# A two-layer graph network: sorted tiles taken in pairs across units, the node normalisation inside the edge loop, and the last nodes in half blocks

### What does this kernel compute?

```python
# first layer: a relational sum, residual, layernorm
x_transformed = einsum('ni,rio->rno', x, weight)              # 8 x 12500 x 128
out = segment_sum(x_transformed[edge_type, dst], src, 12500) + bias
x = layernorm(x + out)
# second layer
h = relu(group_norm(concat([x[src], edge_attr]) @ W1a + b1a))  # 212500 x 256, 8 groups
h = relu(group_norm(h @ W1b + b1b))                            # 212500 x 128
agg = segment_sum(h, dst) / maximum(count(dst), 1)
g = relu(group_norm(concat([x, agg]) @ W2a + b2a))             # 12500 x 256
x = layernorm(x + g @ W2b + b2b)
```

### What does the change do?

The first layer takes the sorted tiles in another order: two neighbouring tiles of each unit in turn, over the 13 units, then the next two (`by_unit`, `by_pair`). The two tiles of a pair share one window of 256 columns and are summed in PSUM, so there are two additions into `acc` a step instead of four. As all units advance together, a block of 128 nodes is finished some steps after its first edges; each finished block is normalised, transposed and multiplied with W1a and W2a (with their biases) in the edge loop, and `phase_nodes1` and the table of transposes fall away. The copy of the gather's indices moves from VectorE to ScalarE, and the products of the attributes have one PSUM buffer and four output buffers. The second layer sums into one table instead of two (`K1`). W2b and its bias are centred once, in place of the mean in the last stage, which now runs as 28 half blocks of 4 and 3 tiles, with two buffers between steps that stand one half block apart, and adds the ready products of x from a table `ux`.

```diff
-K1 = 2
+K1 = 1
-SPAN = 192
+SPAN = 256
+PAIRS = 2
+COVER = 10
...
@@ phase_edges0
+    NODE = DEEP * (COVER + 1)
+    SQUARE, VAR, SCALE, SAVE_X1, KEEP_T, KEEP_A, SAVE_A = NODE + 3, NODE + 4, NODE + 5, NODE + 8, NODE + 10, NODE + 15, NODE + 17
...
+        def tile_at(slot, at, lag):
+            i = at(lag, DEEP) if slot == lag % DEEP else None
+            return None if isinstance(i, int) and i >= Y_TILES else i
...
+        def copy_node(act, i):
+            if had(i, 1):
+                act.wait_ge(centred, i)
+            nc.scalar.copy(node[:], k.acc[:, bass.ds(i * P, P)]).then_inc(node_ready, 1)
...
+        def scale_node(dve, i):
+            dve.wait_ge(sd_ready, i + 1)
+            nc.vector.reciprocal(rs[:], sd[:]).then_inc(reciprocal, 1)
+            dve.wait_ge(reciprocal, i + 1)
+            if had(i, 1):
+                dve.wait_ge(turned, i)
+                dve.wait_ge(x1_out, i * 16)
+            nc.vector.tensor_scalar(x1[:], ps_s, rs[:, 0:1], None, ALU.mult).then_inc(x1_ready, 1)
...
+        def multiply_node(pe, i):
+            pe.wait_ge(xT_ready, i + 1)
+            if had(i, 1):
+                pe.wait_ge(xa_kept, i)
+            both = ps_xa[:].rearrange("p l h -> p (l h)")
+            nc.tensor.matmul(both, k.ones3[:], k.a_rows[:].rearrange("i l h -> i (l h)"), start=True, stop=False)
+            nc.tensor.matmul(both, xT[:], k.wa_x[:].rearrange("p l h -> p (l h)"), start=False, stop=True).then_inc(xa_ready, 1)
...
@@ vector_steps
-                for slot, at in spans(dve, SUM):
+                for slot, at in spans(dve, SCALE):
                     if (q := at(0)) is not None:
-                        if had(q, DEEP):
-                            dve.wait_ge(gathered[slot], uses(q - DEEP, slot, 16 * QT, DEEP))
-                        nc.vector.tensor_copy(y_idx[:, slot, :], k.y_rows[:, bass.ds(q * QT, QT)]).then_inc(y_ready, 1)
                         if had(q, DEEP):
                             dve.wait_ge(spans_ready, q - (DEEP - 1))
                         nc.vector.tensor_tensor(picks[:, slot], k.iota[:].unsqueeze(1).broadcast_to((P, QT, SPAN)),
                                                 spread(k.src_rel[:, bass.ds(q * QT, QT)], P, SPAN), ALU.is_equal).then_inc(picks_ready, 1)
                     if (q := at(SUM)) is not None:
+                        firsts = [dve.value_load(k.src_first[0:1, bass.ds(q * PAIRS + j, 1)], min_val=0, max_val=NODES) for j in range(PAIRS)]
                         dve.wait_ge(spans_ready, q + 1)
-                        for j in range(QT):
-                            first = dve.value_load(k.src_first[0:1, bass.ds(q * QT + j, 1)], min_val=0, max_val=NODES)
+                        for j in range(PAIRS):
...
-                            nc.vector.tensor_tensor(span, ps_span[:, at_slot(slot, SUM), j, 0:SPAN], span, ALU.add).then_inc(added_up, 1)
+                            nc.vector.tensor_tensor(span, ps_span[:, at_slot(slot, SUM), j * SPAN:(j + 1) * SPAN], span, ALU.add).then_inc(added_up, 1)
+                    if (i := tile_at(slot, at, VAR)) is not None:
+                        sum_squares(dve, i)
+                    if (i := tile_at(slot, at, SCALE)) is not None:
+                        scale_node(dve, i)
...
@@ scalar_steps
+                for slot, at in spans(act, KEEP_A):
+                    if (q := at(0)) is not None:
+                        if had(q, DEEP):
+                            act.wait_ge(gathered[slot], uses(q - DEEP, slot, 16 * QT, DEEP))
+                        nc.scalar.copy(y_idx[:, slot, :], k.y_rows[:, bass.ds(q * QT, QT)]).then_inc(y_ready, 1)
+                    if (q := at(KEEP)) is not None:
+                        keep_products(act, at_slot(slot, KEEP, DEEP), q)
+                    if (i := tile_at(slot, at, NODE)) is not None:
+                        covered = PAIRS * DEEP * (i + COVER)
+                        act.wait_ge(added_up, min(covered, PAIRS * Q) if isinstance(i, int) else covered)
+                        copy_node(act, i)
...
-def phase_nodes1(nc, k):
...
@@ phase_nodes2
-    LOAD, MEAN, HIDDEN, OUT, LAST, STORE = 0, 1, 2, 3, 4, 5
+    PARTS = ((0, 4), (4, NB))
+    CHUNKS = len(PARTS) * BLOCKS
+    TURN, HIDDEN, ROOT, BACK, OUT, LAST, STORE = 0, 1, 2, 3, 4, 5, 6
...
-                        nc.tensor.matmul(psU[:, j, :], k.ones3[:], k.b2a_row[:], start=True, stop=False)
-                        nc.tensor.matmul(psU[:, j, :], xT[:, s, j, :], k.w2a_x[:], start=False, stop=False)
-                        last = nc.tensor.matmul(psU[:, j, :], aggT[:, j, :], k.w2a_g[:], start=False, stop=True)
+                    for j in range(after - first):
+                        last = nc.tensor.matmul(psU[:, c % RING, j, :], aggT[:, c % RING, j, :], k.w2a_g[:], start=True, stop=True)
...
+                    for j in range(n):
+                        last = nc.vector.scalar_tensor_tensor(out=u[:, c % RING, j], in0=psU[:, c % RING, j], scalar=cnt[:, c % RING, j:j + 1],
+                                                              in1=ux[:, slot, first + j], op0=ALU.mult, op1=ALU.add)
```

More of the change, by code:

```diff
@@ L250, in _, with tables @@
         def _(pe):
-            def tables(x):
-                for t in y_tiles_at(x):
+            def tables(tiles):
+                for t in tiles:
                     slot = t % RING
@@ L468, in _ @@
             at = 0
[L469 to L473, removed]
+            both = [(k.wa_x[:, 0, :], P, G), (k.w1a_e[:], P, G), (k.w1b_c[:, 0, :], P, G), (k.w1b_c[:, 1, :], P, G), (k.wa_x[:, 1, :], P, G),
+                    (k.w2a_g[:], P, G), (k.w2b_c[:, 0, :], P, 1), (k.w2b_c[:, 1, :], P, 1)] + [(row[n][:], 1, rows[n][2]) for n in rows]
+            for w, parts, groups in both:
+                v = w.rearrange("p (g k) -> p g k", g=groups)
+                m = mean[0:parts, 0:groups]
                 nc.vector.tensor_reduce(m, v, AX.X, ALU.add).then_inc(centred, 1)
@@ L543, in phase_edges0 @@
         ea = sb("e0_ea", [P, RING, QE], FP32)
[L544 to L548, removed]
+        edge_a = sb("e0_edge_a", [P, DEEP, QT * H], FP32)
+        node, square, x1, xT = (sb(f"e0_{n}", [P, P], FP32) for n in ("node", "square", "x1", "xT"))
+        xa = sb("e0_xa", [P, 2, H], FP32)
+        ss, sd, rs = (sb(f"e0_{n}", [P, 1], FP32) for n in ("ss", "sd", "rs"))
+        ps_span = ctx.enter_context(nc.psum_tensor("e0_ps_span", [P, RING, BANK], FP32))
+        ps_a = ctx.enter_context(nc.psum_tensor("e0_ps_a", [P, QT * H], FP32))
+        ps_node = ctx.enter_context(nc.psum_tensor("e0_ps_node", [P, RING, BANK], FP32))
+        ps_xa = ctx.enter_context(nc.psum_tensor("e0_ps_xa", [P, 2, H], FP32))
+        ps = ps_span[:].rearrange("p r (j c) -> p r j c", c=C)
+        ps_s, ps_t, ps_rows = ps_node[:, 0, 0:P], ps_node[:, 1, 0:P], ps_span[:, :, 0:P]
         y_ready, picks_ready, spans_ready, added_up = sem("e0_y_idx_ready"), sem("e0_picks"), sem("e0_spans"), sem("e0_added_up")
@@ L575, in multiply_attributes @@
             pe.wait_ge(ea_in[slot], uses(q, slot, 16))
[L576 to L577 removed]
+            if had(q, 1):
+                pe.wait_ge(a_kept, q)
             for j in range(QT):
[L579 removed]
+                last = nc.tensor.matmul(ps_a[:, j * H:(j + 1) * H], ea[:, slot, j * P:(j + 1) * P], k.w1a_e[:], start=True, stop=True)
             last.then_inc(a_ready, 1)
@@ L583, in keep_products @@
             act.wait_ge(a_ready, q + 1)
[L584 to L590, removed]
+            if had(q, DEEP):
+                act.wait_ge(a_stored[slot], uses(q - DEEP, slot, 16, DEEP))
+            nc.scalar.copy(edge_a[:, slot, :], ps_a[:]).then_inc(a_kept, 1)
@@ new lines, in copy_node, with centre_node, square_node @@
+        def copy_node(act, i):
+            if had(i, 1):
+                act.wait_ge(centred, i)
+            nc.scalar.copy(node[:], k.acc[:, bass.ds(i * P, P)]).then_inc(node_ready, 1)
+        def centre_node(pe, i):
+            pe.wait_ge(node_ready, i + 1)
+            if had(i, 1):
+                pe.wait_ge(x1_ready, i)
+            nc.tensor.matmul(ps_s, node[:], k.centre[:], start=True, stop=True).then_inc(centred, 1)
+        def square_node(act, i):
+            act.wait_ge(centred, i + 1)
+            if had(i, 1):
+                act.wait_ge(var_ready, i)
+            nc.scalar.activation(square[:], ps_s, ACT.Square).then_inc(squared, 1)
@@ new lines, in save_x1, with turn_node, keep_turned @@
+        def save_x1(sp, i):
+            sp.wait_ge(x1_ready, i + 1)
+            sp.dma_start(k.x1[bass.ds(i * P, P), :], x1[:]).then_inc(x1_out, 16)
+        def turn_node(pe, i):
+            pe.wait_ge(x1_ready, i + 1)
+            if had(i, 1):
+                pe.wait_ge(xT_ready, i)
+            nc.tensor.transpose(ps_t, x1[:], k.eye[:]).then_inc(turned, 1)
+        def keep_turned(act, i):
+            act.wait_ge(turned, i + 1)
+            if had(i, 1):
+                act.wait_ge(xa_ready, i)
+            nc.scalar.copy(xT[:], ps_t).then_inc(xT_ready, 1)
```

(190 more changed lines are left out.)

438 lines of the change are left out of this document (142 added, 296 removed).

### What does the profiler show before the change?

One profiled execution on the slowest core, in us unless ns is written; L12 is line 12 of the kernel. 1 busy time (PEld: TensorE's weight loads), 2 busy tenths in 40 slices (PEclk: granted clock), 3 DMA queues, 4 the chain that ended last, 5 costly groups with the idle time before them and its releaser, 6 DMA issues. The chain is left out here.

```text
span 5524.1 us, 107253 instructions
## 1 busy us (share of the span) xinstructions
PE 4456.9 (81%) x26903; PEld 3712.0 (67%) x26903; DVE 3893.1 (70%) x6483; ACT 2673.7 (48%) x4444; POOL 3611.2 (65%) x3369
## 2 busy tenths in 40 slices
PE   6747677667767777766679999999999999999788
PEld 3326566556656666655568888888888888888655
DVE  8844444444444444443389999999999999999655
ACT  3311111111111111111178888888888888888522
POOL 2127777777777777774077777777777777777200
PEclk8878988999898888898789999999999999999888
DMA  5456666666666666664466666666666666666322
GB/s 199 187 211 201 198 192 203 201 201 198 200 200 197 201 200 200 196 197 156 169 191 189 188 187 188 188 189 185 187 188 189 188 189 189 190 190 188 95 97 90
DMA packets 444435, 1021.07 MB, mean 185 GB/s; under 512 B 145876, under 2 KB 174040, under 8 KB 442840
## 3 DMA queue, kind: packets, MB, share of 16 engines
q1 hardware_dynamic: 309240, 679.93, 36.8%
q0 software_dynamic: 133120, 327.37, 21.1%
q10 hardware_dynamic: 2016, 13.08, 0.6%
HBM read 691.60 MB, written 328.41 MB: 185 GB/s over the span
## 5 line engine op out<-in xcount | busy, mean ns | idle before, releaser
L971 POOL DMA_INDIRECT e_xa<-xa_table,e_xa_idx x1664 | 1884.8, 1133 | 694.4 <-issue 495.8
L624 POOL DMA_INDIRECT e_vals<-y_table,e_y_idx x1664 | 1663.2, 1000 | 584.3 <-issue 457.0
L668 DVE TENSOR_TENSOR acc<-e_ps_span,acc 128x192 f32 x1664 | 595.3, 358 | 1190.3 <-DVE acc L668 609.2
L586 ACT COPY e_edge_a<-e_ps_a 128x1024 f32<-128x1024 f32 x416 | 420.9, 1012 | 1835.7 <-PE e_ps_a L579 1773.1
L705 PE MATMUL e_ps_span<-e_picks,e_vals 128*128 128x192 f32 x3328 | 746.1, 375 | 628.1 <-DMA e_vals<-y_table,e_y_idx 435.1
L705 PEld LDWEIGHTS e_ps_span<-e_picks,e_vals 128*128 128x128 f32 x3328 | 628.1, 216 | 760.9 <-DVE acc L668 731.6
L579 PE MATMUL e_ps_a<-w1a_e,e_ea 128*128 128x256 f32 x3328 | 890.0, 416 | 75.1 <-DMA e_ea<-in_ea_T 75.1
L579 PEld LDWEIGHTS e_ps_a<-w1a_e,e_ea 128*128 128x128 f32 x3328 | 707.7, 216 | 169.1 <-DMA e_ea<-in_ea_T 72.2
L1011 PE MATMUL e_psB<-w1b_c,e_hT 128*128 128x128 f32 x3328 | 687.3, 288 | 0.0
L1012 PE MATMUL e_psB<-w1b_c,e_hT 128*128 128x128 f32 x3328 | 644.8, 276 | 0.0
L1055 ACT ACTIVATE e_hT<-e_psT,gn1a 128x512 f32<-128x512 f32 x832 | 632.8, 761 | 3.4 <-PE e_psT L986 3.3
(11 more groups left out here) (181 smaller groups left out, 5625.5 us busy)
## 6 DMA issues: line engine op xcount, KB each, us to landing
edge_a<-e_edge_a SPq DMA_DIRECT2D x416, 512.0 KB
e_edge_a<-edge_a SPq DMA_DIRECT2D x416, 512.0 KB
e_ea<-in_ea_T SPq DMA_DIRECT2D x416, 256.0 KB
y_table<-t_y SPq DMA_DIRECT2D x98, 512.0 KB, 2.7
e_vals<-y_table,e_y_idx POOLq DMA_INDIRECT x1664
e_xa<-xa_table,e_xa_idx POOLq DMA_INDIRECT x1664
sums<-e_window_sums SPq DMA_DIRECT2D x416, 32.2 KB
n_sums<-sums SPq DMA_DIRECT2D x28, 451.5 KB, 3.9
```

Source lines behind the costliest of these rows:

```text
L624: nc.gpsimd.indirect_dma_start(vals[:, slot, j, :], None, k.y.rearrange("n (r c) -> (n r) c", r=R), bass.IndirectOffsetOnAxis(ap=y_idx[:, ...
L668: nc.vector.tensor_tensor(span, ps_span[:, at_slot(slot, SUM), j, 0:SPAN], span, ALU.add).then_inc(added_up, 1)
L971: nc.gpsimd.indirect_dma_start(xa[:, s, j, :], None, k.xa, bass.IndirectOffsetOnAxis(ap=xa_idx[:, s, j:j + 1], axis=0)).then_inc(gathered[ ...
```

### What were the times without the change?

| | before |
|---|---|
| median of 3 runs | 5514.38 us (5509.7 to 5527.51) |
| the profiled execution | 5525.89 us, span 5524.1 us |
| busy: TensorE, VectorE, ScalarE, GpSimd | 81%, 70%, 48%, 65% |
| granted TensorE clock, mean | 0.927 |
| gathers of the first layer (GpSimd, L624) | 1664, 1663.2 us busy, 584.3 us idle ahead of them |
| one-hots of the first layer (VectorE, L659) | 416, 955 ns each |
| additions into acc (VectorE, L668) | 1664, 358 ns each |

### What did the forecast say?

It took GpSimd's gather issue to bound the first layer's loop and serial chains the node and last stages. 5514 - 150 (node stage) - 140 (last stage) + 40 (loop) = 5264; predicted 5260 us, between 5150 and 5390.

### Did it help?

Run time went down by 4.3%.

The changed kernel takes 5278.51 us (median of 4 runs, 5273.82 to 5289.82) against 5515.34 us before: ratio 0.9571, 95% interval 0.9548 to 0.9593, 237 us less. It was forecast at 5260 us (5150 to 5390).

| stretch, us | before | after | difference |
|---|---|---|---|
| start to the first gather of the first layer | 358.4 | 376.2 | +17.8 |
| first to last gather of the first layer | 2209.4 | 2240.4 | +31.0 |
| from there to the first gather of the second layer (node stage, or its tail) | 188.6 | 44.4 | -144.2 |
| from there to the last store of edge sums | 2431.1 | 2422.1 | -9.0 |
| from there to the end (last stage) | 336.6 | 188.8 | -147.8 |

A forecast was written before the change was run, and what follows sets the result against it.

The forecast's parts named there:

- The node work is hidden, not cheaper: Node stage: its work runs in the loop on idle engines, about five tiles stay behind, an estimated 50 us; -150 us.
- The last stage shrinks because TensorE loses 110 us of products: Last stage: products with x (80.4 us) and bias (29.4 us) go, TensorE 283 to about 173 us, stage some 210; -140 us.
- a wait of 121 us of a reduce for the square ahead of it: Last stage: with half blocks a reduce need no longer wait 121.1 us for the square ahead; part of the -140 us.
- Wider one-hots hold up the gathers: First layer's loop: 256-column one-hots hold gathers 0.6 us on average against 0.4; with index copy, +0.1 us x 416 = +40 us.
- Taking the index copy off VectorE gives 0.1 us a step back: First layer's loop: moving the index copy off VectorE gives up to 0.1 us back, counted within the loop's +40 us.
- the halved additions off the path: First layer's loop: VectorE's halved additions are off the path; no time was counted for them.

### Why the sum was right, and which of its steps were not

The kernel went from 5515 to 5279 us for two reasons. The normalisation of the nodes, a stage of its own of 188.6 us between the layers, moved into the first layer's loop, where TensorE, VectorE and ScalarE had idle time, and left 44.4 us behind it. And the last stage, a chain over all engines in which none was full, fell from 336.6 to 188.8 us. The forecast, 5260 us, was made of -150, -140 and +40 us for these two and the loop; they measured -144, -148 and +31, with +18 us ahead of the loop that it did not have. Its differences held, in part because errors cancelled: it put the two stages at 204 and 354 us before and at 50 and 210 us after, all of them 6 to 21 us too long. Of its reasons one failed and one told half of the cause.

- **The node work is hidden, not cheaper: held.** With the node work put 120 steps later, so that 30 more of the 98 blocks lay behind the loop, the stretch between the layers grew by 117.2 us, 3.91 us a block. The old stage took 188.6 / 98 = 1.92 us a block. In the open the new form is twice as slow; inside the loop it cost 0.08 us a step at most, since GpSimd's gathers set the loop's pace.

- **The last stage shrinks because TensorE loses 110 us of products: the size came, the reason is half of the cause.** The forecast named the lost products with x and their bias, and the end of a wait of 121 us of a reduce for the square ahead of it, but it took the stage's length from TensorE's 283 - 110 = 173 us, with VectorE of like size. Over the stage itself TensorE was busy for 269.5 us before and 143.9 after, and VectorE, busy in 163 of 189 us and in 98% of the middle, sets the pace. The gain comes from two things that cannot simply be added: the lost products, and the overlap of half blocks, whose links now stand in different steps. Four kernels with the new stage show it: with the links of a half block in different steps or put back into one, and with each product with W2a done once or twice. Doing it twice adds 196 products of 128x256, as many and of the same shape as the lost products with x:

| last stage, us | product with W2a once | twice |
|---|---|---|
| links of a half block in different steps | 188.8 | 200.1 |
| links of a half block in one step | 276.5 | 354.0 |

In one step, a serial chain as before the change, these added products cost 77.5 us; with the overlap in place only 11, as 24 of the 35 us by which TensorE's busy time grew fell into time in which it had been idle, until TensorE was full. And the overlap is worth 88 us without the added products and 154 with them. In the kernel before, the products with x and their bias stood on the chain with some 97 of 336.6 us, so the forecast was right that they counted there. What failed is the step that takes the new length from their loss: VectorE sets it, and with the overlap in place as many products cost 11 us. From 336.6 to 276.5 us, 60 us belong to the removed work and to the half blocks together; no run separates them.

- **Wider one-hots hold up the gathers: held.** A gather that started while VectorE wrote one-hots, and was held, ended 0.82 us after them, in the median, in either kernel. Going from 192 to 256 columns made the write 1.22 us instead of 0.955, nearly the 1.25 us from gather to gather, and the steps in which a gather started during it went from 304 to 413 of 416. The forecast put the hold at 0.4 us a step before and 0.6 after, if the phase is random; it was 93 / 416 = 0.22 and 164 / 416 = 0.39. Both were too high by some 0.2 us, and the difference of 0.2, measured as 0.17, came out because these errors cancel: that is luck. With the one-hots written 192 wide again and nothing else changed (the products stay 256 wide, so that edges beyond column 191 are summed wrongly), the loop was 56.7 us shorter. The Trainium skill, page "SBUF — State Buffer", section "SBUF: two separate sides", says that VectorE and GpSimd share a pair of ports, that the instruction which starts first holds it to its end while the other waits, and that a VectorE operation with two SBUF inputs takes part in this only against a GpSimd one that reads SBUF. The traces agree for the gathers: the one-hots read two tensors from SBUF, the gathers their indices; a gather that started first was not held; and the gathers that started while VectorE added from PSUM into `acc`, with one input in SBUF, and before the next one-hots, took 0.943 us on average before (430 gathers) and 0.944 after (273), 0.961 at most. The other half of that rule the traces do not show: in the changed kernel the one-hots that started during a gather took 1.218 us and the others 1.226.

- **Taking the index copy off VectorE gives 0.1 us a step back: the size came, the reason failed.** Pauses between gathers, beyond the usual 0.305 us, did go from 40 us, 0.1 us a step, to nothing. But with the copy put back on VectorE the loop took 2239.2 us against 2240.4, and no pause over 0.7 us came back. 17 of the 40 us lay in three pauses in the first 44 us of the loop, where the first matmuls waited 13.6 us for edge attributes. Of the rest, some 9 us were waits for the index copy, which in the kernel before stands behind four additions of 0.36 us with 0.49 us between them; the changed kernel has two of 0.43, 0.14 apart. 4 us more were waits for TensorE, and for 10 the profile names nothing. The forecast called the halved additions off the path, and that is the likelier error. It is argued, not shown: TensorE's higher clock in the loop (0.96 instead of 0.90) is a second candidate.

- **Missed: 18 us ahead of the loop.** 8.5 of them are the index copy's new place: ScalarE issues seven transfers of zeros, 7.5 us, before its first copy, and with the copy on VectorE the first gather came 8.5 us sooner. Some 7.5 us more are twelve further copies of single rows at 0.63 us each (`b2b_rows` in four columns and the rows of b1a), which the weights stage issues one after the other.

### What carries over to other kernels?

Work that waits for the end of a loop can be moved into it for next to nothing if one engine sets the loop's pace and the data can be made ready piece by piece; a sorted order that sweeps all parts at once did that here, and some 90 of 98 blocks vanished behind gathers. In a stage where no engine is full, price a change by its chain, not by an engine's busy time: first put the links of the chain into different steps, then see which engine is left, and how close behind it the next one is. Here TensorE, busy in 84% of the middle of the last stage, stood behind VectorE with 98%, and 35 us more of its work were enough to put it in front. And an operation that holds up the pacing engine is to be kept shorter than the time between that engine's starts: here 0.27 us more of it cost 57 us over 416 steps.

### What did the runs show of the hardware that had not been expected?

A serial chain went with a lower granted TensorE clock, and its matmuls took longer. The stage behind the edges had a granted clock of 0.94 with the half blocks overlapped (1.00, the 2.4 GHz level, in its middle), 0.84 with their chain in one step and 0.77 with the doubled product in that chain; the same matmul took 0.40, 0.51 and 0.52 to 0.55 us. TensorE was busy in 76%, 62% and 70% of these three, so its busy share alone does not order them, and no run separates what the clock cost from what the waiting cost. In the tail of node blocks behind the loop the clock was 0.63, and with 30 blocks more 0.55, near the 1.2 GHz level; the product of one block took 2.08 us there and 1.12 us inside the loop, where the clock was 0.96, near the 2.4 GHz level.
